# State matmuls in 64x32 tiles half a pair apart, multiplier rows on ScalarE, ternary weights without GpSimd

**Profile.** One profiled execution on the slowest core, in us unless ns is written; L12 is line 12 of the kernel. 1 busy time (PEld: TensorE's weight loads), 2 busy tenths in 40 slices (PEclk: granted clock), 3 DMA queues, 4 the chain that ended last, 5 costly groups with the idle time before them and its releaser, 6 DMA issues.

```text
span 443.0 us, 8332 instructions
## 1 busy us (share of the span) xinstructions
PE 357.3 (81%) x2621; PEld 261.1 (59%) x2621; DVE 351.0 (79%) x1059; ACT 239.1 (54%) x451; POOL 275.3 (62%) x256
## 2 busy tenths in 40 slices
PE   0848999639998897999889665969999999999700
PEld 0313433214544343767768455859999999999600
DVE  8899999957699997999989764757778777877820
ACT  1546999931212214887987554514565656555520
POOL 9425666667973960243487688787777755545672
PEclk9986999959999999999999996989999999999955
DMA  3004654317431000211122114133232322211110
GB/s 100 24 24 95 132 107 107 95 49 240 170 148 50 2 1 24 72 49 50 47 85 67 36 47 120 56 86 87 81 92 86 99 71 72 70 56 36 44 53 18
DMA packets 46970, 32.64 MB, mean 74 GB/s; under 512 B 26720, under 2 KB 39776, under 8 KB 46928
## 3 DMA queue, kind: packets, MB, share of 16 engines
q1 hardware_dynamic: 41168, 18.07, 16.6%
q0 software_dynamic: 5184, 13.78, 8.7%
q10 hardware_dynamic: 576, 0.27, 0.3%
HBM read 16.23 MB, written 13.77 MB: 68 GB/s over the span
## 4 chain that ended last, share of the span: by engine, by line
PE 29%; POOL 13%; DVE 10%; issue 5%; ACT 1%; DMA 1%; POOLq 0%; SPq 0%; DVEq 0%; ACTq 0%
PE bank L492 7%; PE bank L495 7%; PE bank L506 6%; PE bank L509 6%; POOL sorted_rows L1275 6%; POOL out L1297 3%; POOL kk L1254 2%; DVE work L851 2%; POOL t_reg L1259 2%; DVE stats L1013 2%; PE bank L482 2%; DVE work L843 1%; DVE nb L1036 1%; ACT u_reg L670 1%; DVE mv L1017 1%
## 5 line engine op out<-in xcount | busy, mean ns | idle before, releaser
L1297 POOL DMA_INDIRECT out<-u_reg,e_reg x71 | 68.2, 960 | 41.4 <-ACT u_reg L670 31.4
L662 ACT ACTIVATE u_reg<-bank 128x512 f32<-128x512 f32 x71 | 42.3, 597 | 62.9 <-PE bank L495 61.3
L1275 POOL DMA_INDIRECT sorted_rows<-t_reg,slot x64 | 64.1, 1001 | 18.9 <-issue 18.8
L1195 POOL TENSOR_TENSOR work<-work 128x512 f32<-128x512 f32 x32 | 41.1, 1305 | 31.6 <-DVE work L741 20.0
L1082 DVE SCALAR_TENSOR_TENSOR u_reg<-e_reg,bank 128x128 f32<-128x128 f32 x71 | 24.6, 346 | 31.5 <-PE bank L509 30.0
L577 ACT ACTIVATE u_reg<-bank 128x512 f32<-128x512 f32 x32 | 17.4, 595 | 58.8 <-PE bank L386 58.8
L492 PE MATMUL bank<-u_reg 128*128 128x128 f32 x284 | 44.8, 282 | 3.3 <-ACT u_reg L656 3.3
L495 PE MATMUL bank<-u_reg 128*128 128x128 f32 x284 | 45.1, 282 | 2.1 <-DVE u_reg L1075 2.1
L778 DVE TENSOR_TENSOR_SCAN work<-work,bank 128x512 f32<-128x512 f32 x16 | 36.5, 2278 | 10.5 <-PE bank L386 4.3
L1254 POOL TENSOR_TENSOR kk<-var_a,half_neg 128x4 f32<-128x4 f32 x16 | 16.6, 1035 | 45.1 <-DVE var_a L1022 45.0
L506 PE MATMUL bank<-u_reg 128*128 128x128 f32 x284 | 43.6, 277 | 0.0
(11 more groups left out here) (195 smaller groups left out, 848.7 us busy)
## 6 DMA issues: line engine op xcount, KB each, us to landing
work<-xT SPq DMA_DIRECT2D x32, 256.0 KB, 2.7
sorted_rows<-o_reg POOLq DMA_DIRECT2D x6, 786.0 KB, 3.7
e_reg<-sorted_rows SPq DMA_DIRECT2D x71, 65.5 KB
out<-u_reg,e_reg POOLq DMA_INDIRECT x71, 2.2
t_reg<-t_reg SPq DMA_DIRECT2D x8, 128.0 KB, 3.2
work<-ew SPq DMA_DIRECT2D x8, 128.0 KB, 2.6
t_reg<-ew SPq DMA_DIRECT2D x1, 1024.0 KB, 6.4
sorted_rows<-t_reg,slot POOLq DMA_INDIRECT x64, 2.4
```

The lines of the kernel that those rows point to most:

```text
L662: af(hs[j % 4], bank[2 + j % 3][:, :], ACT.Silu).then_inc(S["d_act"], 1)
L1195: g.tensor_tensor(acc[k % 3][h], acc[k % 3][h], tmp[h], ALU.add).then_inc(S["a_add"], 1)
L1275: g.indirect_dma_start(sorted_rows, bass.IndirectOffsetOnAxis(ap=slot[:, t:t + 1], axis=0), z_rows[:, t, :], None).then_inc(S[f"scat{b}"], 16)
L1297: g.indirect_dma_start(out, bass.IndirectOffsetOnAxis(ap=zs[j % ZN][:, DM:DM + 1].bitcast(I32), axis=0), yt[j % YR], None).then_inc(S[f"d_ ...
```

**Starting point.**

| | before |
|---|---|
| median of 3 runs | 443.67 us (443.54 to 447.72) |
| the profiled execution | 444.74 us |
| its span | 443.0 us |
| TensorE matmul busy | 357.3 us (81%) |
| VectorE busy | 351.0 us (79%) |
| GpSimd busy | 275.3 us (62%) |
| ScalarE busy | 239.1 us (54%) |

**Reference program.**

```python
u = silu(conv(x1) + conv_b)                       # 256 channels
def step(h, u_t):                                 # h: batch, 256 channels, 16 states
    h = dA * h + dB * u_t[..., None]
    y = jnp.einsum('bdn,dn->bd', h, C_param)
    return (h, y)
x = layernorm(x + (ys * silu(x2)) @ out_proj_w.T + out_proj_b)
def _bit_quant(W):
    scale = clip(mean(abs(W), axis=-1), 1e-5)
    return clip(round(W / scale), -1, 1) * scale
# each token: shared expert + the chosen one of 8 experts, then a layernorm
```

**Patch.**

- A pair's state matmuls are cut by row halves: half z of the channels contracts rows 64z to 64z+63 only, in place of all 128 rows. A step issues the lower half of pair s alternately with the upper half of pair s-1.
- States use three PSUM banks in place of two and are issued two pairs ahead of the outputs.
- The multiplier rows are made by ScalarE, in two activations with a scale per partition, in place of one GpSimd multiplication.
- The second comparison of the ternary weights and the subtraction are one VectorE operation for each row of weights, with the bound as a per-partition scalar; the negated scale takes up the sign. GpSimd's subtractions go.

```diff
+        state_bank = [bank[4], bank[5], bank[7]]
...
-            def chunk_states(p):
-                if p >= 2:
-                    pe.wait_ge(S["b_h"], p - 1)
+            def half_states(p, z):
+                if p >= 3:
+                    pe.wait_ge(S["b_h"], p - 2)
+                rows = slice(HALF * z, HALF * (z + 1))
                 for m in range(2):
+                    for h in range(NH):
+                        to = slice(64 * z + 32 * h, 64 * z + 32 * h + 32)
+                        yield mm(state_bank[p % 3][to, NC * m:NC * (m + 1)], enter[rows, h, 2 * p + m, 32 * z:32 * z + 32],
+                                 u_all[rows, h, :, 2 * p + m, :], start=True, stop=True)
+
+            def chunk_states(s):
+                low = half_states(s, 0) if s < NP else ()
+                high = half_states(s - 1, 1) if s else ()
+                for n, pair in enumerate(itertools.zip_longest(low, high)):
                     for z in range(2):
-                        for h in range(NH):
-                            rows = slice(64 * z + 32 * h, 64 * z + 32 * h + 32)
-                            last = mm(bank[4 + p % 2][rows, NC * m:NC * (m + 1)], enter[:, h, 2 * p + m, 32 * z:32 * z + 32],
-                                      u_all[:, h, :, 2 * p + m, :], start=True, stop=True)
-                            if m == 1:
-                                last.then_inc(S["b_s"], 1)
+                        if n >= NH and pair[z] is not None:
+                            pair[z].then_inc(S["b_s"], 1)
...
             chunk_states(0)
+            chunk_states(1)
             for p in range(NP):
...
-                outputs(p, lambda: chunk_states(p + 1) if p + 1 < NP else None)
+                outputs(p, lambda: chunk_states(p + 2) if p + 2 <= NP else None)
...
+            def multipliers(p):
+                if p >= 2:
+                    act.wait_ge(S["b_h"], p - 1)
+                for m in range(2):
+                    af(decay_row[p % 2][:, NC * m:NC * (m + 1)], first_mask[:, :, :].rearrange("p b c -> p (b c)"), ACT.Copy,
+                       scale=decay[:, 2 * p + m:2 * p + m + 1]).then_inc(S["b_d0"], 1)
...
             def scan(p):
-                dve.wait_ge(S["b_s"], 4 * (p + 1))
-                dve.wait_ge(S["b_d0"], p + 1)
+                dve.wait_ge(S["b_s"], min(4 * p + 6, 4 * NP))
+                dve.wait_ge(S["b_d0"], 2 * (p + 1))
                 if p >= 2:
                     dve.wait_ge(S["b_y"], 4 * (p - 1))
-                v.tensor_tensor_scan(states[p % 2], decay_row[p % 2], bank[4 + p % 2], 0.0, ALU.mult,
+                v.tensor_tensor_scan(states[p % 2], decay_row[p % 2], state_bank[p % 3], 0.0, ALU.mult,
                                      ALU.add).then_inc(S["b_h"], 1)
...
+            def w_below(n, c):
+                cols, rows = chunk(n, c)
+                dve.wait_ge(S["w_q"], n_w[0])
+                for row in range(rows.start, rows.stop):
+                    at = slice(WD[n] * row, WD[n] * (row + 1))
+                    last = v.scalar_tensor_tensor(out=tern[n][:, at], in0=nat[n][:, at], scalar=below[n][:, row:row + 1],
+                                                  in1=tern[n][:, at], op0=ALU.is_lt, op1=ALU.subtract)
+                last.then_inc(S["w_sub"], 1)
...
-            def multipliers(p):
-                if p >= 2:
-                    pool.wait_ge(S["b_h"], p - 1)
-                mask = first_mask[:, :, :].rearrange("p (a b) c -> p a (b c)", a=1).broadcast_to([P, 2, NC])
-                step = decay[:, 2 * p:2 * p + 2].rearrange("p (m a) -> p m a", a=1).broadcast_to([P, 2, NC])
-                g.tensor_tensor(decay_row[p % 2].rearrange("p (m x) -> p m x", m=2), mask, step, ALU.mult)\
-                    .then_inc(S["b_d0"], 1)
...
-            def w_subtract(m):
-                n, c = divmod(m, WC)
-                cols, rows = chunk(n, c)
-                pool.wait_ge(S["w_q"], W_LOW[n] + c + 1)
-                g.tensor_tensor(tern[n][:, cols], tern[n][:, cols], nat[n][:, cols], ALU.subtract)\
-                    .then_inc(S["w_sub"], 1)
```

More of the change, by code:

```diff
@@ L1 @@
+import itertools
 from contextlib import ExitStack
@@ L572, in _ @@
                         first_tap(k + 1, h)
+            def multipliers(p):
[4 more added lines that the diff above has]
+                       scale=decay[:, 2 * p + m:2 * p + m + 1]).then_inc(S["b_d0"], 1)
+            act.wait_ge(S["a_tr"], NH * NBLK)
+            act.wait_ge(S["tb_place_decay"], 16 * 4)
+            multipliers(0)
+            multipliers(1)
             def b_evac(p):
@@ L580, in _ @@
             for p in range(NP):
+                if p + 2 < NP:
+                    multipliers(p + 2)
                 b_evac(p)
@@ L807, in w_scale, with w_above @@
                     w_step(lambda: v.tensor_scalar(below[n], scale[n], -0.5, None, ALU.mult))
-            def w_compare(n, c, low):
+                    w_step(lambda: v.tensor_scalar(scale[n], scale[n], -1.0, None, ALU.mult))
+            def w_above(n, c):
                 cols, rows = chunk(n, c)
[L811 to L817, removed]
+                bound = above[n][:, rows].rearrange("p (r a) -> p r a", a=1).broadcast_to([P, rows.stop - rows.start, WD[n]])
+                w_step(lambda: v.tensor_tensor(tern[n][:, cols].rearrange("p (r d) -> p r d", d=WD[n]),
+                                               nat[n][:, cols].rearrange("p (r d) -> p r d", d=WD[n]), bound, ALU.is_gt))
+            def w_below(n, c):
[6 more added lines that the diff above has]
+                last.then_inc(S["w_sub"], 1)
             def prepare_weights(m):
@@ L822, in prepare_weights @@
                     w_scale(stage // 3, c)
+                elif stage == 1 or stage == 4:
+                    w_above(stage // 3, c)
                 elif stage < 6:
-                    w_compare(stage // 3, c, stage % 3 == 2)
+                    w_below(stage // 3, c)
             for p in range(2, NP):
@@ L1195, in _ @@
                     g.tensor_tensor(acc[k % 3][h], acc[k % 3][h], tmp[h], ALU.add).then_inc(S["a_add"], 1)
-            def multipliers(p):
-                if p >= 2:
-                    pool.wait_ge(S["b_h"], p - 1)
-                mask = first_mask[:, :, :].rearrange("p (a b) c -> p a (b c)", a=1).broadcast_to([P, 2, NC])
-                step = decay[:, 2 * p:2 * p + 2].rearrange("p (m a) -> p m a", a=1).broadcast_to([P, 2, NC])
-                g.tensor_tensor(decay_row[p % 2].rearrange("p (m x) -> p m x", m=2), mask, step, ALU.mult)\
-                    .then_inc(S["b_d0"], 1)
             pool.wait_ge(S["a_tr"], NH * NBLK)
             pool.wait_ge(S["consts"], 8)
-            pool.wait_ge(S["tb_place_decay"], 16 * 4)
-            multipliers(0)
-            multipliers(1)
             sorted_fill = sorted_rows.rearrange("(n p j) w -> n p j w", j=FILL, p=P)
@@ L1214, in _ @@
             for n in range(PAGES // FILL):
-                multipliers(n + 2)
                 pool.wait_ge(S["unused"], n + 1)
@@ L1279, in _ @@
                 root(k)
-                if 1 <= k <= WC:
-                    w_subtract(WC + k - 1)
                 if k == WC:
@@ L1322 @@
 W_AT = 4
-W_LOW = (8 + 5, 8 + 5 + 5 + 8 + 5)
 def kernel(**inputs):
```

**Estimate beforehand.** TensorE was taken to bound the 73.4 us state stage: 12 us less from the state matmuls and about 2 us of waits start the next stage 14 us earlier, with perhaps 1 us more there, giving 429 us, between 423 and 438.

**After the run.** New time over old: 0.9587, so faster.

The kernel after takes 427.81 us (median of 4 runs, 425.54 to 428.24) against 444.39 us for the kernel before (4 runs, 443.54 to 447.72). The ratio is 0.9587, with a 95% interval of 0.9545 to 0.963: 4.1% faster. The profiled execution has a span of 426.3 us against 443.0 us.

What follows compares the result with a forecast made beforehand.

Steps and rivals of the forecast that it cites:

- The tiles' term: State matmuls on TensorE: time goes by streams per row, 1.3 us a step, 22 us in place of 34.2, 12 us less.
- The different banks and the extra step: State matmuls: two row halves run side by side in different banks; the half-pair lag makes 17 steps of 1.3 us.
- the feared step of 3.4 us: State matmuls: without overlap across row halves the stage grows 23 us, kernel about 464 us; slower by over 1%: chance 0.04.
- That TensorE bounded the whole stage: State stage, first state matmul to last output matmul: TensorE's three matmul groups fill 71.3 of 73.4 us.
- That GpSimd's work made the scan slow: VectorE's scan in the state stage: 1.22 us with GpSimd idle, 3.00 us beside a GpSimd subtraction of 3.17 us.
- The waits: State stage: TensorE's waits for VectorE's scan should go as the scan hides behind TensorE, worth about 2 us.
- The next stage: Stage behind the state stage: starts 14 us earlier, hands on nearly all; perhaps 1 us more from its GpSimd subtractions.
- under 1 us as forecast: ScalarE in the state stage: two short multiplications more a pair, estimated at under 1 us.

**Why the prediction came out right, and where its steps missed.**

The forecast was 429 us, from 423 to 438; measured were 427.8 us. The main cause of the gain is that the state matmuls now stream two column tiles over the same rows in place of four (a stream is the passing of a matmul's moving columns through one column tile). Half is enough, since the `enter` weights of one channel half are zero in the other 64 rows. TensorE's state step for a pair fell from 2.15 to 1.34 us, and VectorE, ScalarE and GpSimd no longer stall beside it. With the new tiles alone put into the kernel before (with their lag and third bank), it took 433.24 us against 445.94.

**The tiles' term was right in its rate and a little large in its sum.** The forecast was 1.3 us a step by streams per row, 12 us less in all. Measured were 1.34 us, with a total of 23.7 against 34.7 us, 11.0 us less (the 34.2 us of the forecast left out six of 256 records). About 1 us was lost in the first two steps, an estimate: their 24 records took 3.62 us, where later steps of 16 and of 8 records took 1.34 and 1.33. TensorE had waited for 10.3 us before them, and its granted clock was 0.50, the lower of its two levels (1.2 GHz), until about 101 us; in the kernel before, behind as long a wait, it was 0.50 only until about 97.5 us. The first Toeplitz step lost 0.65 us in the same way (1.98 against 1.33). Why the clock rose later is not shown.

That a step's time goes with the streams over a row was a guess then. The runs bear it out: sixteen 64x32 matmuls with four streams per row half took 2.09 us, eight with two streams 1.27, and four of 128x64 with two streams 1.28. With four streams each row also has twice the matmuls in a step, so the number at once and the amount per row are not told apart.

**The different banks and the extra step were not needed.** The forecast let the two row halves overlap because they write different banks, at the price of a 17th step. That the halves overlap was right: the feared step of 3.4 us did not come. But issuing four lower and then four upper matmuls took 1.35 us a step (425.67 us in all), and with both halves of one pair in one bank, with no lag, a step took 1.34 us (426.58 us in all). The lag of half a pair buys nothing that these runs can measure. The Trainium skill, "TensorEngine Tiling (Array Packing)", Gotcha 1: PSUM Pressure, says that row tiles cannot access the same bank at the same time. The run with two row halves in one bank, in different partitions, shows no loss from it.

**That TensorE bounded the whole stage was wrong.** Between 123 and 165 us of before, VectorE was busy for 41.4 of 42.0 us and TensorE for 38.4. A gain on TensorE alone would have stopped there. It did not, since stalls beside the same matmuls were what filled VectorE: with the new tiles alone, its same operations were busy for 38.8 us of the stage in place of 62.5. The forecast did not have this step, so that its number held here was luck.

**That GpSimd's work made the scan slow, 3.00 in place of 1.22 us, was wrong.** With the 128x32 tiles put back alone, and no multiplication or subtraction on GpSimd, the scan still took 2.48 us on average. With the new tiles and GpSimd's work kept, a scan took 1.21 us beside a GpSimd subtraction and 1.22 us beside a state step. Even in the trace of before, a scan at 101.64 us ran beside a GpSimd memset of 3.20 us and took 1.22, as no state step ran with it. A scan of 3.00 us beside a subtraction of 3.17 us had been read as one slowing the other; both were slowed by the 128x32 matmuls that ran with them (with the new tiles such a subtraction took 1.30 to 1.77 us). The Trainium skill, "SBUF — State Buffer", SBUF: two separate sides, says that on the engine side only the port pair shared by VectorE and GpSimd causes contention. This case differs: in one run, two ScalarE activations took 0.93 us beside a state step with two streams and 2.67 us beside one with four.

**The waits were worth more than forecast.** The forecast was 2 us, close to what the busy times of the three matmul groups, 71.3 us together, leave of 73.4 us. But neighbouring groups overlap: counted once, TensorE was busy for 68.75 us, and its idle time of 4.65 us went to zero. The `leave` matmuls' row of the profile before had shown it: 4.6 us of waits for the scan. So 11.1 us of work and 4.6 us of waits make the 15.7 us of the state stage, where 14 were forecast. The next stage was forecast to give 1 us and gave 1.3; that this comes from its GpSimd subtractions was not tested.

**The parts of the change.** The ratio to the kernel before was 0.971 with the tiles alone (0.962 to 0.979), 0.984 with everything but the tiles (0.976 to 0.992), and 0.959 with both. The tiles carry the larger part of the gain. With everything but the tiles the stage's waits are gone, but TensorE keeps 4.13 us a pair. With the tiles alone, five scans wait 12.7 us for multipliers that GpSimd makes late, and TensorE waits 4.2 us for scans; in the kernel after, with the multipliers on ScalarE (0.92 us a pair, under 1 us as forecast), both waits are gone. How the rest divides between multipliers and weights was not measured.

**What to carry to other kernels.**

When small matmuls are packed into column tiles, count how many of them stream over the same rows at once: here four over the same rows took 2.1 us where two took 1.3, and VectorE, ScalarE and GpSimd slowed beside them. Look for rows whose weights are zero: a tile without them streams less for the same result. Where operations of all engines get slow at the same moments, look in the timeline for what TensorE runs then before blaming the one engine that happens to be busy. A full VectorE can be full of stalls, and the change that frees it can lie on another engine.

**What the runs showed of the hardware that was not expected.**

- Operations stall beside four streams whether they read or only write SBUF: GpSimd's first memset (128x1572) took 1.41 us in the kernel after, 5.03 us with the 128x32 tiles back, and 5.14 us with each 64x32 matmul issued twice. How the stall comes about inside the chip is not shown; the runs tell only what sets it off.
- Row halves issued one behind the other still overlap: four lower and four upper matmuls took 1.35 us, four alone 1.33 us.
